# Slot mixture: the lag between the two lane pairs goes from six stages to none

## The diff under test

One constant, the lag that the four streams (GpSimd, TensorE, ScalarE, VectorE) of the slot mixture hand to `lanes_apart`, goes from 6 to 0. With lag 0 each step of each stream is one stage for lanes 0, 1, 2 and 3 in turn; the steps that the lag put before and after the loop for one pair alone are gone. The instructions of a clip, their sizes, buffers and semaphores stay.

```diff
 EXPERTS = 8
 SLOTS = 32
 L2_EPS = 1e-6
-MIXTURE_LAG = 6
+MIXTURE_LAG = 0
 MIXTURE_LANES = 4
```

## The program it belongs to

```python
def _L0_ffn_ref(X, slot_params, scale, W_down, b_down, W_up, b_up):
    Xn = l2_normalize(X, axis=-1)
    sp = l2_normalize(slot_params, axis=1) * scale
    logits = jnp.einsum('bmd,dnp->bmnp', Xn, sp)
    D = jax.nn.softmax(logits, axis=1)
    C = jax.nn.softmax(logits.reshape(b, m, n * p), axis=2).reshape(b, m, n, p)
    X_tilde = jnp.einsum('bmd,bmnp->bnpd', Xn, D)
    H = jax.nn.gelu(jnp.einsum('bnpd,ndh->bnph', X_tilde, W_down) + b_down[None, :, None, :], approximate=False)
    Y_tilde = jnp.einsum('bnph,nhd->bnpd', H, W_up) + b_up[None, :, None, :]
    return jnp.einsum('bnpd,bmnp->bmd', Y_tilde, C)
...
h = h + _L0_ffn_ref(_layernorm(h, axis=-1), ...)
```

## Baseline

| | before |
|---|---|
| median of three runs | 3352.68 us |
| the profiled execution's own time | 3349.92 us |
| its span | 3348.1 us |
| TensorE matmuls busy (PE) | 2863.0 us, 86% |
| TensorE weight loads busy (PEld) | 1996.3 us, 60% |
| VectorE busy (DVE) | 1733.1 us, 52% |
| ScalarE busy (ACT) | 1670.4 us, 50% |
| GpSimd busy (POOL) | 163.0 us, 5% |

### Profiler output for the unedited kernel

One profiled execution on the slowest core, in us unless ns is written; L12 is line 12 of the kernel. 1 busy time (PEld: TensorE's weight loads), 2 busy tenths in 40 slices (PEclk: granted clock), 3 DMA queues, 4 the chain that ended last, 5 costly groups with the idle time before them and its releaser, 6 DMA issues. The chain is left out here.

```text
span 3348.1 us, 54041 instructions
## 1 busy us (share of the span) xinstructions
PE 2863.0 (86%) x20336; PEld 1996.3 (60%) x20336; DVE 1733.1 (52%) x4988; ACT 1670.4 (50%) x3330; POOL 163.0 (5%) x258
## 2 busy tenths in 40 slices
PE   6999999999579996897888988889889588888887
PEld 2444444444256664665676666766667477777776
DVE  5576666666455553544353452543534555555553
ACT  6777777777223332334363552634626244444443
POOL 0000000000000000110000000000000000000000
PEclk9999999999789997557999999999999788878787
DMA  0000000000000000000000000000000100000000
GB/s 27 4 5 3 5 2 4 2 2 0 15 1 1 0 0 8 0 0 26 2 1 2 2 1 2 1 2 2 1 2 1 58 5 5 5 5 5 5 5 5
DMA packets 12835, 18.41 MB, mean 5 GB/s; under 512 B 2491, under 2 KB 10992, under 8 KB 12528
## 3 DMA queue, kind: packets, MB, share of 16 engines
q1 hardware_dynamic: 12656, 15.92, 1.5%
HBM read 12.85 MB, written 3.06 MB: 5 GB/s over the span
## 5 line engine op out<-in xcount | busy, mean ns | idle before, releaser
L510 PE MATMUL tok_psum<-tok_h,tok_cw 128*128 128x500 f32 (+2 forms) x1504 | 682.9, 599 | 13.1 <-ACT tok_h L458 12.7
L510 PEld LDWEIGHTS tok_psum<-tok_h,tok_cw 128*128 128x128 f32 x1504 | 287.8, 199 | 309.2 <-issue 282.3
L610 DVE BATCH_NORM_STATS2 tok_stats<-tok_psum 128x6 f32<-128x500 f32 (+3 forms) x544 | 329.0, 639 | 185.3 <-PE tok_psum L510 118.3
L433 ACT ACTIVATE tok_h<-tok_psum,tok_vecs 128x500 f32<-128x500 f32 (+2 forms) x544 | 325.1, 645 | 157.1 <-DVE tok_stats L610 156.1
L458 ACT ACTIVATE tok_h<-tok_h,tok_aff 128x1000 f32<-128x1000 f32 (+4 forms) x272 | 304.3, 1151 | 63.9 <-DVE tok_aff L629 63.1
L895 DVE TENSOR_REDUCE sink_neg<-sink_psum 125x2 f32<-125x498 f32 x384 | 238.2, 671 | 126.9 <-PE sink_psum L839 80.1
L1783 ACT ACTIVATE sink_row<-sink_psum 128x750 f32<-128x750 f32 x96 | 76.4, 796 | 336.9 <-PE sink_psum L860 336.9
L839 PE MATMUL sink_psum<-sink_kpad,sink_q 128*125 128x250 f32 x768 | 188.8, 392 | 35.0 <-ACT sink_kpad L967 30.6
L839 PEld LDWEIGHTS sink_psum<-sink_kpad,sink_q 128*125 128x125 f32 x768 | 144.8, 196 | 61.1 <-ACT sink_kpad L967 36.1
L1766 ACT ACTIVATE sink_km<-sink_psum,sink_neg 125x250 f32<-125x250 f32 x384 | 151.7, 533 | 45.7 <-DVE sink_neg L895 44.4
L886 ACT ACTIVATE sink_kt<-sink_psum,sink_neg 125x249 f32<-125x249 f32 x384 | 154.1, 547 | 29.0 <-DVE sink_neg L895 28.9
(11 more groups left out here) (347 smaller groups left out, 4812.5 us busy)
## 6 DMA issues: line engine op xcount, KB each, us to landing
tok_x<-in_x SPq DMA_DIRECT2D x16, 157.4 KB
out_h<-rout_o SPq DMA_DIRECT2D x16, 93.8 KB
out_h<-rout_o SPq DMA_DIRECT2D x16, 93.0 KB
rout_vec<-in_r_rows SPq DMA_DIRECT2D x1, 1344.0 KB
tok_cw<-in_cw SPq DMA_DIRECT2D x1, 896.0 KB
rout_w<-in_r_w SPq DMA_DIRECT2D x1, 768.0 KB, 7.8
sink_vec<-in_s_rows SPq DMA_DIRECT2D x1, 576.0 KB, 4.7
rout_w<-in_r_w SPq DMA_DIRECT2D x1, 576.0 KB, 10.2
```

The source lines that it names most:

```text
L433: act.activation(dst, src, ACT.Identity, bias=vecs[:, layer, 0:1]).then_inc(l.evac[layer], 1)
L510: last = pe.matmul(to[:, 0:inside * HT], cw[:, 3 * (layer - 1) + t, :], src[:, first:first + stride * (inside - 1) + 1:stride, :], start=( ...
L610: dve.bn_stats(l.stats[layer][:, k, :], bank(l, layer, k)[:, 0:real]).then_inc(l.seen[layer], 1)
```

## Measured

The edit hardly moved the run time (+0.33%).

The changed kernel takes 3363.51 us (median of 16 runs, 3349.34 to 3373.31), the kernel before 3350.99 us in its 16 runs (3348.37 to 3355.24). The ratio is 1.0033, with a 95% interval of 1.002 to 1.0047: 12.5 us slower. The profiled execution took 3361.84 us, its span is 3360.1 us. TensorE matmuls are busy 2843.3 us in it (2863.0 before), weight loads 1989.8 us, VectorE 1732.7 us, ScalarE 1659.8 us. So TensorE, which bounds the mixture, got 20 us less busy time for the same 20336 matmuls, and the kernel still got longer.

What follows compares the result with a forecast made beforehand. TensorE was taken to bound the slot mixture; four turns of 14.3 us idle make 57 us against 27, 30 us more, 32 us with hand-over losses, at unchanged clocks: 3385 us, range 3368 to 3400 us.

Steps and rivals of the forecast that it cites:

- TensorE bounds the mixture: Slot mixture: TensorE busy 179.69 of 209 us, VectorE 102.55 us; work unchanged, only TensorE's idle time, about 27 us, changes.
- the heads: Start of each turn: four READs, four NORMEDs and the first SCALED leave TensorE without work 12.4 us, in four turns.
- the waits for the softmax weights: Each turn of the mixture: TensorE waits for the softmax weights, as the 1.43 us seen at the start.
- the other stages: Stages behind the softmax weights: four lanes cover each other, 0.5 us idle allowed a turn.
- the hand-over between stages: Mixture: a little time lost between stages, raising the added time from 30 us to 32 us.
- I take the mix of clocks as unchanged: Mixture: TensorE's granted clock stays as before, averaging 0.53, nearly all work at 1.2 GHz.
- a faster clock could give time back: Mixture: half of each turn's 45 us TensorE work near 2.4 GHz returns some 11 us; kernel about 3340 us; chance faster 0.05.
- a 12 us pause in every turn spoke against longer fast stretches: Mixture turns: fast-clock stretches were short before, and a 12 us pause each turn argues against longer ones.

## Review

### Why the prediction got the direction right and the size wrong

**What bounds the mixture, and where the cost comes from: right.** The forecast was that TensorE bounds the mixture and that four lanes in step leave it idle while VectorE does the heads, about 12.4 us in each of four turns, 57 us idle instead of 27, 30 us more. Measured: a pause of 12.97 us at the second turn, 58.4 us idle instead of 27.3, 31.1 us more. Its terms held as well: the heads left TensorE idle for 51.4 us in the four turns, counted from the first READ, which the first matmul follows 11.9 us later (49.6 forecast), the waits for the softmax weights took 5.7 us (5.7 forecast), and the other stages 0.3 us where 2 us were allowed. The 2 us more that were added for the hand-over between stages did not show.

**The step that failed: "I take the mix of clocks as unchanged".** The forecast knew that a faster clock could give time back, set it aside because a 12 us pause in every turn spoke against longer fast stretches, and so arrived at 32 us slower, 3385 us. Measured were 12.5 us slower, 3363.5 us. In the traces the same 704 matmuls of the mixture were busy 161.1 us instead of 179.7, at a mean granted clock of 0.57 instead of 0.53: 31.1 us of new idle time less 18.6 us of busy time are the 12.5 us. That is the main cause of the measured outcome: the pause costs what was forecast, and the in-step order wins back more than half of it at the clock, 4.7 us a turn. The forecast had priced this way, with 11 us a turn if half of the work ran near 2.4 GHz, and then put it at nothing.

**The reason given for that step was wrong too.** The pause neither takes the clock nor brings it. In-step lanes with the heads hidden in the turn before, so without the pause, had 27.6 us idle and 162.7 us busy at 0.58, and the kernel took 3331.5 us, faster than before. With the pause but the two pairs three stages apart, busy time was 188.9 us at 0.51, and the kernel took 3400.7 us. What did take the clock away was small gaps. When TensorE was made to wait for all four lanes at each stage, with the order otherwise in step, gaps of 0.4 to 1.4 us brought busy time back to 179.5 us at 0.52, and the kernel took 3372.4 us. The kernel before waited 17 times inside the stages, 20.0 us in all; the changed one 5 times, 6.0 us. The run with the gaps has one trace, so it settles the direction more than the amount; an estimate from the spans puts its four executions at 175 to 186 us of busy time and the 16 of the changed kernel at 148 to 173 us, if only the clock in the mixture differs between executions.

**What stays open.** Work without gaps did not always get the faster clock. In the kernel before, TensorE was busy for 27.5 us without a gap at 0.50, and the whole first turn of the changed kernel ran at 0.50 in one trace. Why the clock rose in some stretches and not in others, and whether the kernel before is held at 1.2 GHz by its gaps or by its mix of stages, no run here shows.

The Trainium skill says in "TensorE: Matmul & The Clock Gate", section "A second HAM failure mode: psum-queue depth-cycling", of one bf16 kernel that small idle moments of TensorE between groups of matmuls made the clock fall and rise. The trace with gaps of 0.4 to 1.4 us agrees in direction, with 179.5 us of busy time against 161.1 us.

**The range.** The measured 3363.5 us lie 4.5 us under its lower end of 3368 us. The range rested on a fixed mix of clocks, and no allowance was made for how much that mix varies from run to run. The kernel before spread over 7 us in 16 runs, the changed one over 24 us (3349.34 to 3373.31). Two traces of the changed kernel, 10.0 us apart, have nearly the same idle time (58.4 and 58.6 us) and busy times of 161.1 and 152.2 us in the mixture. In the first of them the first turn ran at 1.2 GHz throughout and took 60.3 us, nearly what the forecast gave a turn (14.3 us idle and 45 us of work); four such turns would take 241 us, 34 us more than before. By this estimate the forecast came out near the price of a run in which the clock never rises, and none of the 16 was that slow.

The Trainium skill says in "TensorE: Matmul & The Clock Gate", section "Part 1: The HAM clock gate (the "warmup" mystery)", that TensorE's clock is slow by default and that activity releases it. The 27.5 us without a gap at 0.50 in the kernel before do not agree: the clock stayed slow there. The Trainium skill adds in the same section that the number of matmuls at the slow clock at the start of one kernel differs from run to run. The two traces of one kernel agree in kind, with busy times 8.9 us apart.

### What to carry to other kernels

Where the profile grants TensorE 0.50 in a stage although it looks busy, a reordering has two prices: the idle time, which could be added up from the rows (57 us forecast, 58.4 measured), and the busy time, which is not a constant. Count the small waits inside the stage too; the order that went from 17 small waits to one long pause a turn got back 18.6 of the 31.1 us that it added in idle time. Best here was both: the stages of all lanes in step, and the next turn's VectorE head hidden inside the running turn (3331.5 us, against 3352.3 us for the kernel before measured beside it).

### What the runs showed of the hardware that was not expected

The Sinkhorn phase, which none of these kernels changes, took 1099.6 us in the kernel before, 1098.0 us in the changed one and 1097.1 us with the next turn's heads moved into the running turn and the amount of code kept. But it took 1078.7 us with the heads moved in the same way and one turn more written out ahead of the loop, and 1075.5 us with TensorE waiting for all four lanes at each stage. TensorE's waits in that phase tell half of it: "issue" is time in which it waited for nothing that the profile shows. Kernel before:

```profile
PE sink_psum L1731 <- issue: 29.4, 12, 2.7
```

Heads moved, one turn more written out:

```profile
PE sink_psum L1752 <- issue: 17.3, 6, 3.2
```

TensorE waiting for all four lanes at each stage:

```profile
PE sink_psum L1735 <- issue: 15.7, 6, 2.8
```

Six of twelve such waits of 2 to 3 us are gone in either, some 12 to 14 us, and TensorE's busy time in the phase fell from 945.1 to 935.9 and 932.6 us at a clock of 0.96 instead of 0.95. Both kernels change the mixture's TensorE stream: one writes out a turn more, and the other has its waits, no more of them in its code, bunched before the first lane of each stage. Either may move the code of the phases behind it; with the written-out turn put back into the loop, the twelve waits came back (30.1 us). That it is the place of the code was not shown further, and for the kernel with the bunched waits it was not tested. The instruction queue of the profile (q8) moved 120 packets there, six fewer than the 126 of the kernel before, but 127 with the written-out turn, so it does not settle it. It means that a total alone can mislead by 20 us here, as it did with the written-out turn: its mixture was forecast at 180 us and took 196.4, and yet the kernel's 3321.7 us met the forecast of 3324 us.
